# A layer of Mamba, experts, attention and experts: earlier table loads, a split set of first constants, and first weights fetched in the stage ahead

## What was changed

In the experts' queue, the load of a turn's W2 is issued ahead of its token rows in place of behind them. W1 and W2 of expert 0 are loaded into two buffers that outlive the stages (those of the Mamba weights) in the last turn of Mamba for the first experts, and in the last but one turn of attention for the second; the experts' block then loads only rows and b2 for its turn 0. The raw w_q, w_k and w_v are loaded into one of these buffers at the end of the first experts' queue, and split at the start of that stage's last turn. The constants' own block is gone: the identity and the -0.5 are made first inside the Mamba block, the rest after the first row's norm, with waits where they are used. VectorE takes the first row's statistics ahead of its preparation of the conv weights, ScalarE begins with an exponential of one column, and the waits for first constants move to their first users.

```diff
@@ -411,6 +411,12 @@
+    k.wide_a, k.wide_b = sb("w_in", [P, NC, 2 * DI]), sb("w_x", [P, ND, XW])
+    k.first_w1 = k.wide_a
+    k.first_w2 = flat_b[:, 0:NH * C].rearrange("p (m c) -> p m c", c=C)
+    k.att_raw = [flat_a[:, i * NC * C:(i + 1) * NC * C].rearrange("p (k n) -> p k n", n=C) for i in range(3)]
+    k.first_ld, k.att_ld, k.att_hi, k.att_lo = (sem(n) for n in ("first_ld", "att_ld", "att_hi", "att_lo"))
...
@@ -423,33 +429,47 @@
-    made, shaped = sem("made"), sem("shaped")
-    with nc.Block() as block:
-        @block.gpsimd
-        def _(pool):
-            for t, v in ((k.ident, 0.0), (k.identb, 0.0), (k.earlier, 0.0), (k.ones, 1.0), (k.future, 0.0),
-                         (k.minus_half, -0.5), (k.empty, 0.0)):
-                pool.memset(t[:], v).then_inc(made, 1)
-            pool.wait_ge(made, 7)
...
-            pool.wait_ge(shaped, 8)
+    k.made, k.ident_ready, k.shaped = sem("made"), sem("ident_ready"), sem("shaped")
...
+def shape_first(pool, k):
+
+    pool.memset(k.ident[:], 0.0).then_inc(k.made, 1)
+    pool.memset(k.minus_half[:], -0.5).then_inc(k.made, 1)
+    pool.wait_ge(k.made, 2)
+    pool.affine_select(out=k.ident[:], in_=k.ident[:], compare_op=ALU.not_equal, fill=1.0, base=0,
+                       pattern=[[-1, P]], channel_multiplier=1).then_inc(k.ident_ready, 1)
...
+def load_first(sp, k, w):
+
+    sp.dma_start(k.first_w1[:], w["W1"][0].rearrange("(k p) h -> p k h", p=P)).then_inc(k.first_ld, 16)
+    sp.dma_start(k.first_w2, w["W2"][0].rearrange("(m p) c -> p m c", p=P)).then_inc(k.first_ld, 16)
-        w_in, w_x = sb("w_in", [P, NC, 2 * DI]), sb("w_x", [P, ND, XW])
+        w_in, w_x = k.wide_a, k.wide_b
...
+            if is_turn(turn, 0) and m == 0:
+                act.wait_ge(first_loaded, 16 * FIRST_CONSTS)
+                act.wait_ge(halved, 5)
...
+            if is_turn(turn, 0) and job == "I0":
+                pe.wait_ge(first_loaded, 16 * FIRST_CONSTS)
+                pe.wait_ge(cleared, 5)
...
+            if is_turn(turn, 0) and m == 0:
+                pe.wait_ge(diag_ready, ND * (DC - 1))
...
+                    if is_turn(turn, B + 1):
+                        sp.wait_ge(ring_mm.sem, ring_mm.at(B, "U3"))
+                        sp.wait_ge(ring_mm.sem, ring_mm.at(B, "Z3"))
+                        load_first(sp, k, w)
...
+                shape_first(pool, k)
...
+                pool.wait_ge(cleared, 5)
                 prompt_rstd(pool, norm, 0)
+                shape_rest(pool, k)
...
-                act.wait_ge(first_loaded, 16 * FIRST_CONSTS)
-                act.wait_ge(halved, 5)
+                act.wait_ge(k.made, 2)
+                act.activation(warm[:], k.minus_half[:, 0:1], ACT.Exp)
                 prompt_apply(act, norm, xt, xt, 0)
...
+                dve.wait_ge(x_ld.sem, x_ld.at(0, 16))
+                prompt_stats(dve, norm, xt, 0)
                 dve.wait_ge(first_loaded, 16 * FIRST_CONSTS)
                 dve.wait_ge(cleared, 5)
                 dve.tensor_scalar(b_z[:], b_in[:, ND:], 0.5, None, ALU.mult).then_inc(halved, 1)
...
+                dve.wait_ge(k.ident_ready, 1)
                 for m in range(ND):
                     for tap in range(DC - 1):
                         dve.tensor_scalar(w_diag[:, m, tap, :], k.ident[:], w_conv[:, m, tap:tap + 1], None,
                                           ALU.mult).then_inc(diag_ready, 1)
-                dve.wait_ge(x_ld.sem, x_ld.at(0, 16))
-                prompt_stats(dve, norm, xt, 0)
...
-                pe.wait_ge(first_loaded, 16 * FIRST_CONSTS)
-                pe.wait_ge(cleared, 5)
-                pe.wait_ge(diag_ready, ND * (DC - 1))
+                pe.wait_ge(k.ident_ready, 1)
...
+                            pe.wait_ge(k.shaped, KIT_SHAPED)
...
+        k.att = ExitStack()
+        k.att_w = [k.att.enter_context(nc.sbuf_tensor("a_" + n, [P, NC, C], F32R, side="right"))
+                   for n in ("wq_hi", "wk_hi", "wv_hi", "wq_lo", "wk_lo", "wv_lo")]
...
-        def load(sp, turn, par, e):
+        def load_w1(sp, turn, par, e):
             sp.wait_ge(w_lo.sem, w_lo.at(turn - 2, WP))
             sp.dma_start(w1[:, par], w["W1"][e].rearrange("(k p) h -> p k h", p=P)).then_inc(w1_loaded[par].sem, 16)
+
+        def load_rows(sp, turn, par, e):
             sp.wait_ge(y_ev.sem, y_ev.at(turn - 2, NR))
             for dst, src in ((rows[:, par], slots[bass.ds(turn * ROWS, ROWS)].rearrange("(r p) c -> p r c", p=P)),
                              (b2[:, par], w["b2"][e].partition_broadcast(P))):
                 sp.dma_start(dst, src).then_inc(loaded[par].sem, 16)
+
+        def load_w2(sp, turn, e):
             sp.wait_ge(w_lo.sem, w_lo.at(turn - 1, 2 * WP))
             sp.dma_start(w2[:], w["W2"][e].rearrange("(m p) c -> p m c", p=P)).then_inc(w2_loaded.sem, 16)
 
-        def weight_piece(piece, par):
+        def load(sp, turn, par, e):
+            load_w1(sp, turn, par, e)
+            load_w2(sp, turn, e)
+            load_rows(sp, turn, par, e)
+
+        def load_first_rows(sp):
+
+            for dst, src in ((rows[:, 0], slots[0:ROWS].rearrange("(r p) c -> p r c", p=P)),
+                             (b2[:, 0], w["b2"][0].partition_broadcast(P))):
+                sp.dma_start(dst, src).then_inc(loaded[0].sem, 16)
+            sp.sem_inc(w1_loaded[0].sem, 16)
+            sp.sem_inc(w2_loaded.sem, 16)
+
+        def load_attention(sp):
+
+            sp.wait_ge(w_lo.sem, w_lo.at(0, 2 * WP))
+            for raw, n in zip(k.att_raw, ("w_q", "w_k", "w_v")):
+                sp.dma_start(raw, w[n].rearrange("(k p) n -> p k n", p=P)).then_inc(k.att_ld, 16)
+
+        def attention_high(act):
+            act.wait_ge(k.att_ld, 48)
+            for raw, high in zip(k.att_raw, k.att_w[0:3]):
+                act.activation(high[:], raw, ACT.Copy).then_inc(k.att_hi, 1)
+
+        def attention_low(dve):
+            dve.wait_ge(k.att_hi, 3)
+            for raw, high, low in zip(k.att_raw, k.att_w[0:3], k.att_w[3:6]):
+                dve.tensor_tensor(low[:], raw, high[:].bitcast(F32), ALU.subtract).then_inc(k.att_lo, 1)
...
+            first = isinstance(turn, int) and turn == 0
+            if first:
+                act.wait_ge(k.first_ld, 32 * nth)
+            elif piece == 0:
                 act.wait_ge(w1_loaded[par].sem, w1_loaded[par].at(pair, 16))
             elif piece == WP:
                 act.wait_ge(w2_loaded.sem, w2_loaded.at(turn, 16))
...
             def _(sp):
-                with sp.Fori(0, E // 2) as pair:
+                load_first_rows(sp)
+                load(sp, 1, 1, 1)
+                with sp.Fori(1, E // 2) as pair:
                     for par in range(2):
                         load(sp, pair * 2 + par, par, pair * 2 + par)
                 with sp.Fori(0, E // 2) as pair:
                     for par in range(2):
                         load(sp, E + pair * 2 + par, par, pair * 2 + par)
+                if nth == 1:
+                    load_attention(sp)
...
+                    if nth == 1 and last(turn):
+                        attention_high(act)
...
+                    if nth == 1 and last(turn):
+                        attention_low(dve)
...
+        wq_hi, wk_hi, wv_hi, wq_lo, wk_lo, wv_lo = k.att_w
...
-        loaded, held = sem("loaded"), sem("held")
...
-                for t, n in ((wq, "w_q"), (wk, "w_k"), (wv, "w_v")):
-                    sp.dma_start(t[:], w[n].rearrange("(k p) n -> p k n", p=P)).then_inc(loaded, 16)
                 load_x(sp, 1, 1)
...
+                    if isinstance(turn, int) and turn == B:
+                        load_first(sp, k, w)
...
-                for nth, tiles in enumerate(((wq_hi, wq), (wk_hi, wk), (wv_hi, wv))):
-                    weight_high(act, nth, *tiles)
...
-                for nth, tiles in enumerate(((wq_lo, wq_hi, wq), (wk_lo, wk_hi, wk), (wv_lo, wv_hi, wv))):
-                    weight_low(dve, nth, *tiles)
...
-                pe.wait_ge(w_lo, 3)
+                pe.wait_ge(k.att_lo, 3)
...
```

More of the change, by code:

```diff
@@ L413, in build_kit @@
     k.iota_e, k.row_base = sb("iota_e", [P, E]), sb("row_base", [P, B])
+    k.wide_a, k.wide_b = sb("w_in", [P, NC, 2 * DI]), sb("w_x", [P, ND, XW])
+    flat_a, flat_b = k.wide_a[:].rearrange("p a b -> p (a b)"), k.wide_b[:].rearrange("p a b -> p (a b)")
+    k.first_w1 = k.wide_a
+    k.first_w2 = flat_b[:, 0:NH * C].rearrange("p (m c) -> p m c", c=C)
+    k.att_raw = [flat_a[:, i * NC * C:(i + 1) * NC * C].rearrange("p (k n) -> p k n", n=C) for i in range(3)]
+    k.first_ld, k.att_ld, k.att_hi, k.att_lo = (sem(n) for n in ("first_ld", "att_ld", "att_hi", "att_lo"))
     k.minus_half = sb("minus_half", [P, NT])
@@ L452, in build_kit, with shape_rest @@
-    return k
+    k.made, k.ident_ready, k.shaped = sem("made"), sem("ident_ready"), sem("shaped")
+    return k
+KIT_SHAPED = 7
+def shape_first(pool, k):
[4 more added lines that the diff above has]
```

(55 more changed lines are left out.)

## The program it belongs to

```python
x = L0_attn_a_x                                   # (16, 512, 256) float32
x = x + mamba(layernorm(x))                       # inner width 512, 16 states, 4 conv taps
x = x + experts(layernorm(x), Wr, W1, b1, W2, b2) # 8 experts, top 2, hidden width 1024
x = x + attention(layernorm(x), w_q, w_k, w_v)    # causal, one head of 256
x = x + experts(layernorm(x), Wr, W1, b1, W2, b2) # the same weights again

def experts(x, Wr, W1, b1, W2, b2):
    probs = softmax(x @ Wr); top 2 of 8; capacity 80 tokens for each (expert, batch row)
    h = relu(einsum('ebnc,ech->ebnh', buf, W1) + b1[:, None, None, :])
    y = einsum('ebnh,ehc->ebnc', h, W2) + b2[:, None, None, :]
    return the chosen rows of y, times their probability, summed over the two choices
```

## Baseline

| what | value |
|---|---|
| median of 3 runs | 3229.64 us |
| profiled execution's own time | 3236.31 us |
| span of the profiled execution | 3234.5 us |
| PE (matmul) busy | 2880.0 us, 89% |
| DVE busy | 2343.9 us, 72% |
| POOL busy | 2186.3 us, 68% |
| ACT busy | 1760.0 us, 54% |
| DMA queue q1, share of 16 engines | 22.1% |

### Its profile

One profiled execution on the slowest core, in us unless ns is written; L12 is line 12 of the kernel. 1 busy time (PEld: TensorE's weight loads), 2 busy tenths in 40 slices (PEclk: granted clock), 3 DMA queues, 4 the chain that ended last, 5 costly groups with the idle time before them and its releaser, 6 DMA issues. The chain is left out here.

```text
span 3234.5 us, 54379 instructions
## 1 busy us (share of the span) xinstructions
PE 2880.0 (89%) x16992; PEld 2285.2 (71%) x16992; DVE 2343.9 (72%) x4219; ACT 1760.0 (54%) x3332; POOL 2186.3 (68%) x1405
## 2 busy tenths in 40 slices
PE   5899989999899898999857999996999985999998
PEld 2566666666666665666547999996777775999998
DVE  2998889888898888988965666564566654666564
ACT  3766767667676566766534444452333333444443
POOL 2888988889888898899955555552233435565554
PEclk8999999999999999999978999997999997999999
DMA  4231222112221122211244445442222223444443
GB/s 106 104 112 67 81 74 71 45 55 81 75 73 42 55 81 76 72 44 53 74 159 137 115 105 129 94 116 53 76 85 85 89 80 111 116 111 110 105 116 48
DMA packets 192660, 281.60 MB, mean 87 GB/s; under 512 B 35943, under 2 KB 164622, under 8 KB 184264
## 3 DMA queue, kind: packets, MB, share of 16 engines
q1 hardware_dynamic: 157128, 236.31, 22.1%
q0 software_dynamic: 35328, 42.76, 7.4%
HBM read 197.28 MB, written 94.72 MB: 90 GB/s over the span
## 5 line engine op out<-in xcount | busy, mean ns | idle before, releaser
L605 POOL TENSOR_TENSOR dbu<-du,bb 128x1024 f32<-128x1024 f32 x512 | 1198.1, 2362 | 66.2 <-DVE hs L755 63.0
L755 DVE TENSOR_TENSOR_SCAN hs<-da,dbu 128x1024 f32<-128x1024 f32 x512 | 1145.4, 2275 | 49.4 <-POOL dbu L605 20.9
L690 ACT ACTIVATE da<-delta 128x512 f32<-128x512 f32 x1024 | 571.3, 595 | 270.2 <-DVE hs L755 249.4
L855 PEld LDWEIGHTS yT<-ident,hs 128*128 128x128 f32 x4096 | 501.7, 150 | 162.3 <-issue 115.1
L855 PE MATMUL yT<-ident,hs 128*128 128x128 f32 x4096 | 552.2, 288 | 27.4 <-DVE hs L755 27.2
L1322 POOL TENSOR_TENSOR ffn_w_lo<-ffn_w,ffn_w_hi 128x512 fp32r<-128x512 f32 x256 | 344.1, 1370 | 177.8 <-ACT ffn_w_hi L1317 173.6
L1368 PE MATMUL ffn_hbank<-ffn_rowsT_hi,ffn_w_hi 128*128 128x320 f32 x1024 | 341.4, 333 | 43.7 <-DVE ffn_hT_lo L1390 41.5
L1402 PE MATMUL ffn_ybank<-ffn_w_hi,ffn_hT_hi 128*128 128x256 f32 x1280 | 365.1, 285 | 0.7 <-DVE ffn_hT_lo L1390 0.7
L1404 PE MATMUL ffn_ybank<-ffn_w_hi,ffn_hT_lo 128*128 128x256 f32 x1280 | 359.5, 281 | 0.0
L1403 PE MATMUL ffn_ybank<-ffn_w_lo,ffn_hT_hi 128*128 128x256 f32 x1280 | 359.3, 281 | 0.0
L1370 PE MATMUL ffn_hbank<-ffn_rowsT_hi,ffn_w_lo 128*128 128x320 f32 x1024 | 322.2, 315 | 0.0
(11 more groups left out here) (237 smaller groups left out, 5271.1 us busy)
## 6 DMA issues: line engine op xcount, KB each, us to landing
bb<-b_rows SPq DMA_DIRECT2D x64, 1024.0 KB, 4.5
ffn_w<-L_ffn_W SPq DMA_DIRECT2D x64, 1024.0 KB, 10.1
slots<-empty SPq DMA_DIRECT2D x40, 530.0 KB, 6.5
ffn_rows<-slots SPq DMA_DIRECT2D x32, 662.5 KB, 5.0
a_x<-x_after_mamba SPq DMA_DIRECT2D x32, 512.0 KB
xt<-L_attn_a_x SPq DMA_DIRECT2D x16, 512.0 KB
x<-L_attn_a_x SPq DMA_DIRECT2D x16, 512.0 KB, 4.1
x_after_mamba<-x SPq DMA_DIRECT2D x16, 512.0 KB, 2.9
```

The source lines that it names most:

```text
L605: pool.tensor_tensor(dbu[:, s % DEEP], du[:, dt, :].unsqueeze(1).to_broadcast([P, SN, T]), bb[:, q * SN:(q + 1) * SN, :], ALU.mult).then_i ...
L690: ins = act.activation(da[:, s % 2, i, :], delta[:, par, dt, :], ACT.Exp, scale=-float(q * SN + i + 1))
L755: dve.tensor_tensor_scan(flat[0], flat[1], flat[2], 0.0, ALU.mult, ALU.add).then_inc(scanned.sem, 1)
L855: mm = pe.matmul(yT[:, j * P:(j + 1) * P], hs[:, s % DEEP, i, j * P:(j + 1) * P], k.ident[:], start=False, stop=(q == QS - 1 and i == SN - ...
```

## On the chip

The kernel now needs 2.2% less time.

The kernel takes 3156.94 us (4 runs, 3152.23 to 3157.99) against 3229.08 us before (4 runs, 3225.42 to 3231.66). The ratio is 0.9777, with a 95% interval of 0.9765 to 0.9788: 72.1 us faster. The forecast was 3164 us with a range of 3140 to 3188.

A forecast was written before the change was run, and what follows sets the result against it. Bound by TensorE inside the experts' turns and by DMA landings and small operations at stage starts. Terms 38 + 8 + 11.5 + 6 + 2 = 66 us take 3229.6 to 3164 us, range 3140 to 3188.

The forecast's parts named there:

- The stall in the turn: Experts' turns: ScalarE waits 3.00 us for W2 at the fifth weight piece, idling TensorE; 38 us counted of 41.5 us.
- first turns that would keep their stall: Expert stages: only the first turn of each keeps its W2 stall, so 38 us is counted of 41.5 us.
- The clock: Experts' turns: matmuls slow just after the stall in eight turns, some 2.2 us each; half of 17 us counted, 8 us.
- One step of the reasoning: Experts' queue: W2 ahead of the rows starts loading some ten microseconds before the turn ends, and lands in time.
- The start: Mamba's start: input asked for 4.5 us earlier, statistics not behind conv weights, ScalarE's table loaded before; 11.5 us.
- The stage starts and attention: Experts' stages: first transposes about 3 us earlier each, 6 us; attention's split goes, 4 us, of which 2 us return.
- The way to the other side: Experts' 32 turns: TensorE without pauses gets the lower clock, some 3 us more each, 3235 us; slower given 0.02.

## Looking back

### Why the prediction was right

The forecast was 66 us less; measured are 72.1 us, inside the range. The main cause of the measured gain is the order of two loads in the experts' queue: with the second weight table (W2) ahead of the token rows and nothing else changed, the old kernel fell from 3230.8 to 3175.0 us, and with that order put back the changed kernel rose to 3210.1 us. (A turn is one expert's work on 640 token rows; each of the two expert stages has 16.)

- **The stall in the turn was right, also in size.** A late W2 held ScalarE at the first of its four W2 pieces, ScalarE's relu and VectorE's part behind it came late, and TensorE waited for them; the forecast counted 38 us for it. TensorE's waits ahead of the first product fell from 41.5 to 1.5 us in the traces. Delaying ScalarE by 2.7 us at the same place, with the transfers untouched, brought 42.9 us of waits and 40 to 43 us of time back. The 3 us held back for first turns that would keep their stall were not there to hold back: the 41.5 us lie in 28 turns, none of them a first or last one.
- **The clock was the term that was mis-sized.** The forecast saw eight turns longer by 2.2 us and counted half of that, 8 us. In the profiled pair all eight went: turns of 33.4 to 34.0 us became turns of 30.1 us. But 0.6 of the 2.2 us is the longer pause in those turns (1.9 us in the mean, 1.3 us in the others), which the waits already hold. The clock itself costs some 1.6 us a turn, an estimate of some 12 us in all: in the kernel with a longer stall made on ScalarE, with pauses alike, turns with the fall took 33.8 us in the mean and turns without it 32.3 us. That the drop follows the stall was right. In that kernel (pauses of 2.0 us) the granted clock fell from 1.00 to 0.50 for somewhat over 3 us in most turns, within 2 us after the pause, and the kernel took 3259.8 us; with a shorter delay of ScalarE, pauses of 1.3 to 1.4 us in nearly all turns, the clock never fell, and it took 3199.9 us. The Trainium skill, "TensorE: Matmul & The Clock Gate", Part 1, calls it a clock gate whose default state is throttled and which activity releases, between 1.2 and 2.4 GHz. The two levels agree: where the granted clock was 0.50, ten matmuls ran in 2 us, and nineteen at 0.99.
- **One step of the reasoning was not what decides.** The forecast said that the table lands in time because its load starts some ten microseconds before the turn ends. It does start 14 us ahead of the rows, but with the load held to the old moment and only placed ahead of the rows, the kernel took 3153.8 us, no more than the change as a whole. The place in the queue is enough: W2 then has no 662.5 KB of rows ahead of it, and lands in 6.5 us (median) in place of 9.7 us. The Trainium skill, "DMA: Bandwidth & Descriptors", in "Two DMAs through the same engine are not ordered", says that within one queue of one DMA engine descriptors start in order but are pipelined. The landing times agree: the rows, in turn, took 7.9 us behind W2 and 5.2 us ahead of it.
- **The start was right and a little small.** 11.5 us were counted, 12.3 us came off the first transposes and 12.2 us off VectorE's first scan. Put alone into the old kernel, the new start brought 20.3 us, with an interval from 13.6 us on, so it may be worth more than the trace shows; what the rest would be stays open.
- **The stage starts and attention were near in the traces, and are not shown in the times.** 6 us were counted for the two expert stages: in the second one it is 10.3 us from the stage's first load to the first product, where it was 12.9 us, so 2.6 us; in the first one 2.8 us came off the first transposes. In attention 4 us less 2 us were counted. The split's removal gives 4.8 us (statistics 4.2 us after the input's issue where it was 9.0 us), and the whole stretch is 3.2 us shorter; a pause of 1.5 us comes in the last expert turn, where ScalarE and VectorE first split the attention weights. The weights loaded in the stage ahead were not timed alone. The load order alone and the start alone brought 55.9 and 20.3 us, together already more than the 72.1 us of all. The kernel with the order put back and the one with only the new start differ by these parts, and take 0.9929 and 0.9941 of the time before, a difference smaller than either interval.
- **The way to the other side did not occur.** The forecast's strongest rival was that TensorE, kept busy without pauses, would get the lower clock more often, and the kernel would take 3235 us. From the third row load of each stage on the granted clock was 1.00 in all 26 turns after, where the mean was 0.98.

### What to carry to other kernels

When one queue carries a load with slack and a load that an engine waits for in the middle of a turn, issue the awaited one first, even if both can only start at the same moment; here the place alone, at the old moment, was worth 56 us (3210.1 us against 3153.8 us). Price a short pause of TensorE by its length: in the stall of the old kernel each turn cost 1.0 to 2.1 us, and eight of the longer ones another 1.6 us or so through the clock. Look for one slow engine's wait three engines downstream: the page of the profile named VectorE as the releaser, but the late party was a DMA that ScalarE waited for.

### What the runs showed of the hardware that was not expected

Pauses of about 2.0 us were enough for the lower clock here, and not every time: 21 turns of 26 fell and five did not, with the same pause. In the old kernel, pauses of 1.57 to 2.11 us came with it in eight turns, while one of 1.93 us did not. In both kernels the fall came 0.3 to 1.7 us after the pause, when matmuls ran again.

The clock goes with the old kernel's spread. Its seven runs in one session lay between 3223.5 and 3239.4 us: the three fastest had a mean granted clock of 0.950 to 0.955, the two slowest 0.948. The kernel with only the load order changed stayed within 3174.4 to 3178.0 us over four runs. That the falls make the spread is not shown, as the kernel with the longer stall falls in most turns and stayed within 2.8 us.
